# Attention row sums from a column of ones in the padded values, division by query rows

**Trace summary.** How to read it: one execution, slowest core, us unless ns; L and a number is a source line. 1 busy time by engine, 2 the same in 40 slices (tenths; PEclk the granted TensorE clock), 3 DMA queues, 4 the chain that set the end, 5 groups by cost and what they waited for, 6 DMA issues and landing times.

```text
span 3618.6 us, 141723 instructions
## 1 busy us (share of the span) xinstructions
PE 3002.0 (83%) x56486; PEld 2095.1 (58%) x56487; DVE 2335.0 (65%) x6150; ACT 1443.2 (40%) x2942; POOL 762.8 (21%) x1063
## 2 busy tenths in 40 slices
PE   3999985899998998999997799992999994008994
PEld 2777764677773445777743566661677764006773
DVE  5777779677776776777743677777677776202223
ACT  3444444444443334444442344446344434002331
POOL 1333310333320000000001222220000003574553
PEclk9999995899999998999988899996899995558997
DMA  7233232222240000000000111112000001112214
GB/s 198 75 75 75 73 91 76 54 47 45 45 128 1 0 0 14 9 10 9 9 1 0 23 18 18 17 28 88 19 20 20 20 20 47 39 37 71 72 46 151
DMA packets 245531, 161.61 MB, mean 45 GB/s; under 512 B 102868, under 2 KB 219514, under 8 KB 244358
## 3 DMA queue, kind: packets, MB, share of 16 engines
q1 hardware_dynamic: 236166, 145.67, 15.4%
q0 software_dynamic: 9216, 13.88, 1.2%
HBM read 107.89 MB, written 56.82 MB: 46 GB/s over the span
## 4 chain that ended last, share of the span: by engine, by line
PE 76%; DVE 9%; issue 5%; POOL 4%; ACT 2%; SPq 2%; DMA 1%; ACTq 0%; DVEq 0%; POOLq 0%
PE ps L573 9%; PE ps L582 9%; PE ps L550 8%; PE ps L516 5%; PE ps L521 5%; PE ps L704 5%; PE ps L824 4%; PE ps L834 4%; PE ps L490 4%; PE ps L544 3%; PE ps L592 3%; POOL slots L1763 3%; PE ps L491 2%; PE ps L496 2%; DVE rec L1288 2%
## 5 line engine op out<-in xcount | busy, mean ns | idle before, releaser
L1257 DVE TENSOR_REDUCE negmax<-ps 128x4 f32<-128x480 f32 (+1 forms) x1280 | 787.4, 656 | 297.9 <-PE ps L521 297.9
L900 ACT ACTIVATE ex<-ps 120x1024 f32<-120x1024 f32 (+1 forms) x640 | 620.4, 1021 | 340.4 <-PE ps L560 340.4
L889 ACT ACTIVATE qk<-ps,qbias 128x128 f32<-128x128 f32 x320 | 117.6, 368 | 771.2 <-PE ps L491 771.2
L1707 POOL TENSOR_SCALAR ffb<-ffb 128x480 bf16<-128x480 int32 (+1 forms) x128 | 232.4, 1816 | 727.3 <-PE ps L560 605.9
L550 PE MATMUL ps<-qk 32*120 32x128 f32 (+1 forms) x10240 | 377.5, 285 | 0.6 <-issue 0.6
L573 PE MATMUL ps<-ex,vpad 120*32 120x128 f32 (+1 forms) x10240 | 347.1, 276 | 1.1 <-issue 1.1
L582 PE MATMUL ps<-ex,onesp 120*32 120x128 f32 (+1 forms) x10240 | 346.4, 276 | 0.0
L550 PEld LDWEIGHTS ps<-qk 32*120 32x120 f32 (+1 forms) x10240 | 314.3, 183 | 22.4 <-issue 0.7
L1237 DVE SCALAR_TENSOR_TENSOR qk<-ps,cols,cpack 128x480 f32<-128x480 f32 (+1 forms) x320 | 231.7, 724 | 128.8 <-ACT qk L889 127.2
L582 PEld LDWEIGHTS ps<-ex,onesp 120*32 120x32 f32 (+1 forms) x10240 | 261.4, 110 | 69.9 <-issue 69.8
L573 PEld LDWEIGHTS ps<-ex,vpad 120*32 120x32 f32 (+1 forms) x10240 | 260.7, 110 | 41.4 <-issue 1.6
(11 more groups left out here) (224 smaller groups left out, 5092.9 us busy)
## 6 DMA issues: line engine op xcount, KB each, us to landing
ffb<-b_dram SPq DMA_DIRECT2D x256, 90.0 KB, 2.2
ctx_sb<-in_ctx SPq DMA_DIRECT2D x256, 60.0 KB, 1.8
ffb<-in_mask SPq DMA_DIRECT2D x256, 60.0 KB, 2.0
slots<-xw SPq DMA_DIRECT2D x1, 10560.0 KB, 30.9
h_all<-slots SPq DMA_DIRECT2D x40, 264.0 KB, 2.8
z<-xw SPq DMA_DIRECT2D x1, 8192.0 KB, 24.9
b_dram<-bparts SPq DMA_DIRECT2D x64, 90.0 KB, 1.8
w_sb<-in_L_W SPq DMA_DIRECT2D x2, 2048.0 KB, 10.2
```

The lines of the kernel that those rows point to most:

```text
L900: act.activation(ex[0:nk, j, c * 1024:(c + 1) * 1024], b_ps[c][0:nk, :], ACT.Exp).then_inc(S["e_ready"], 1)
L1257: dve.tensor_reduce(negmax[:, j, HG * g:HG * g + HG], a_ps[g % 2][:, 0:HG * nk].rearrange("p (a n) -> p a n", a=HG), AX.X, ALU.max, negate ...
L1707: pool.tensor_scalar(mask4[:, j, :, :].rearrange("p c n -> p (c n)"), raw[:, j, :, :].rearrange("p c n -> p (c n)"), 0.0, MASKED, ALU.is_e ...
```

**Starting point.**

- median of 3 runs: 3623.54 us (3618.13 to 3624.65)
- the profiled execution: 3620.76 us, its span 3618.6 us
- TensorE busy: 3002.0 us, 83% of the span
- VectorE busy: 2335.0 us, 65%
- ScalarE busy: 1443.2 us, 40%
- POOL busy: 762.8 us, 21%

**Computes.**

```python
q = (query @ Wq.T + bq) * d ** (-0.5)
k = key_ @ Wk.T + bk
v = value @ Wv.T + bv
q, k, v = heads(q), heads(k), heads(v)               # b, h, s, d
scores = einsum('bhqd,bhkd->bhqk', q, k) + bias      # distances, a mask or a causal mask, by layer
attn = softmax(scores, axis=-1)                      # layer 3: p / (sum(p) + 1e-06)
out = einsum('bhqk,bhkd->bhqd', attn, v)
return out.transpose(0, 2, 1, 3).reshape(b, sq, e) @ Wo.T + bo     # layer 3: no Wo
```

**Change tried.** The heads are laid out anew on the host: weights and biases of queries, keys and values are put in another order of heads, so that two heads (k) with 16 columns each share a 32-column strip, in two halves (b). `vpad` has, for each head, 8 columns of values, a column of ones and 7 zeros. One pass, `values`, then gives numerators and sums at once, in two blocks of 128 columns in `back`; `onesp` and `denominators` go.

ScalarE copies that result to SBUF (`copy_values`). TensorE multiplies it with `pick9`, which picks the nine columns of each head and turns the result to query rows (`by_row`: two matmuls, 72 moving columns each). VectorE takes the reciprocal of 16 sums per row and multiplies the 128 numerators with them, so the quotient lies queries by features. Where an output projection follows (stages 0, 1, 2 and 4) TensorE transposes it back (`turn_out`) and ScalarE copies the transpose (`copy_out`) before `project_out`; in stage 3 it is added to `x` as it is.

The order changes with it. On TensorE `turn_max` moves into the middle of the products L550; `turn_out` stands between them and `less_max`; `project_v` goes ahead of `turn`; `project` no longer follows the denominators but the second half of the scores, and waits there for `x_done` and `vpad_ready`; `by_row` comes last; `values` waits for `o_ready` and `oT_ready`. On VectorE `divide` goes ahead of `keys`, `values_in` is done one item ahead and, with `new_stats`, stands ahead of the last two maxima. On ScalarE `copy_out` stands ahead of the exponentials and `copy_values` behind `copy_turned`.

Left out of the diff below: names of semaphores, the constant `pick9` (ones that pick column e of head m from row 16 m + e), and the host's new order of heads.

```diff
...
         ffb = sb("ffb", [P, 2, NH * P], BF16)
-        rec = sb("rec", [P, 2, P])
+        rec = sb("rec", [P, 2, NH])
+        pv_sb = qk[:, 0:2, P:3 * P]
+        o_sb = qk[:, 0:2, 3 * P:4 * P]
...
-        num_ps, den_ps, v_ps = (back[:, k * P:(k + 1) * P] for k in range(3))
+        v_ps = front[:, 2 * P:3 * P]
+        pv_ps, oT_ps, tr_ps = back[:, 0:2 * P], back[:, 0:P], back[:, 2 * P:2 * P + NH * (DH + 1)]
...
@@ -543,8 +547,9 @@
                                 mine = bank(g).rearrange("p (a n) -> p a n", a=HG)[:, :, 32 * m:32 * m + 32]
                                 pe.matmul(mine, bias4(j, part)[of, m, :], bc(identb[of, of], HG),
                                           start=part == 0 and m == 0, stop=False, skip_group_check=True)
-                    turn_max(I)
                     for k in range(HG):
+                        if k == 2:
+                            turn_max(I)
                         for g in range(NG):
                             of = slice(g * 32, g * 32 + 32)
                             pe.matmul(bank(g)[:, k * P:(k + 1) * P], kblk[of, j, k * nk:(k + 1) * nk], qs[of, j, :],
@@ -561,70 +566,83 @@
                                            start=False, stop=True, skip_group_check=True)
                     mm.then_inc(S["b_ready"], 1)
 
-                def numerators(I):
+                def values(I):
 
                     t, j = I
                     pe.wait_ge(S["vpad_ready"], nth("vpad_ready", s, num(I)))
                     pe.wait_ge(S["e_ready"], nth("e_ready", s, num(I), 2, 2))
-                    for k in range(HG):
-                        for g in range(NG):
-                            of = slice(g * 32, g * 32 + 32)
-                            h = g * HG + k
-                            pe.matmul(num_ps[of, :], vpad[0:nk, j, k, of], ex[0:nk, j, h * P:(h + 1) * P],
-                                      start=k == 0, stop=k == HG - 1, skip_group_check=True)
-
-                def denominators(I):
-                    t, j = I
-                    for k in range(HG):
-                        for g in range(NG):
-                            of = slice(g * 32, g * 32 + 32)
-                            h = g * HG + k
-                            mm = pe.matmul(den_ps[of, :], onesp[0:nk, k, :], ex[0:nk, j, h * P:(h + 1) * P],
-                                           start=False, stop=k == HG - 1, skip_group_check=True)
+                    for b in range(2):
+                        for k in range(2):
+                            for g in range(NG):
+                                of = slice(g * 32, g * 32 + 32)
+                                h = g * HG + 2 * b + k
+                                mm = pe.matmul(pv_ps[of, b * P:(b + 1) * P], vpad[0:nk, j, 2 * k + b, of],
+                                               ex[0:nk, j, h * P:(h + 1) * P], start=b == 0 and k == 0, stop=k == 1,
+                                               skip_group_check=True)
                     mm.then_inc(S["pv_ready"], 1)
 
+                def by_row(I):
+
+                    t, j = I
+                    pe.wait_ge(S["pvs_ready"], nth("pvs_ready", s, num(I)))
+                    for b in range(2):
+                        mm = pe.matmul(tr_ps[:, b * 72:b * 72 + 72], pv_sb[:, j, b * P:(b + 1) * P], pick9,
+                                       start=True, stop=True)
+                    mm.then_inc(S["tr_ready"], 1)
+
+                def turn_out(I):
+                    t, j = I
+                    pe.wait_ge(S["o_ready"], nth("o_ready", s, num(I)))
+                    pe.transpose(oT_ps, o_sb[:, j, :], ident).then_inc(S["oT_out"], 1)
+
                 def project_out(I):
                     t, j = I
-                    pe.wait_ge(S["o_ready"], nth("o_ready", s, num(I)))
-                    if s == 3:
-                        mm = pe.transpose(o_ps, oT[:, j, :], ident)
-                    else:
-                        mm = pe.matmul(o_ps, oT[:, j, :], wm[:, 3, :], start=True, stop=True)
-                    mm.then_inc(S["wo_ready"], 1)
+                    pe.wait_ge(S["oT_ready"], nth("oT_ready", s, num(I)))
+                    pe.matmul(o_ps, oT[:, j, :], wm[:, 3, :], start=True, stop=True).then_inc(S["wo_ready"], 1)
 
                 def body(I, has):
                     now, done, last, nxt, far = I, item(I, -2), item(I, -1), item(I, 1), item(I, 2)
                     if has(0):
                         scores_by_key(now, not has(-1))
+                    if has(-2) and s != 3:
+                        turn_out(done)
+                    if has(0):
                         less_max(now)
                     if has(1):
                         scores_by_query(nxt, False, 0)
-                    if has(-2):
+                    if has(-2) and s != 3:
                         project_out(done)
-                    if has(2):
-                        turn(far)
                     if has(0):
                         pe.wait_ge(S["vpad_ready"], nth("vpad_ready", s, num(now)))
                     if has(1):
                         project_v(nxt)
+                    if has(2):
+                        turn(far)
                     if has(-1):
-                        numerators(last)
+                        if has(-2):
+                            pe.wait_ge(S["o_ready"], nth("o_ready", s, num(done)))
+                            if s != 3:
+                                pe.wait_ge(S["oT_ready"], nth("oT_ready", s, num(done)))
+                        values(last)
                     if has(1):
                         scores_by_query(nxt, False, 1)
+                    if has(2):
+                        if has(-2) and s != 3:
+                            pe.wait_ge(S["x_done"], nth("x_done", s, num(done)))
+                        pe.wait_ge(S["vpad_ready"], nth("vpad_ready", s, num(nxt)))
+                        project(far)
                     if has(-1):
-                        denominators(last)
-                    if has(2):
-                        if has(-2):
-                            pe.wait_ge(S["x_done"], nth("x_done", s, num(done)))
-                        project(far)
+                        by_row(last)
 
                 pe.wait_ge(S["stage_go"], GO[s])
                 pe.wait_ge(S["stage_w_in"], W_IN[s])
                 turn((0, 0), True)
+                pe.wait_ge(S["xcT_ready"], nth("xcT_ready", s, 0))
+                project_v((0, 0))
                 project((0, 0))
-                project_v((0, 0))
                 scores_by_query((0, 0), True, 0)
                 scores_by_query((0, 0), True, 1)
+                pe.wait_ge(S["vpad_ready"], nth("vpad_ready", s, 0))
                 turn((0, 1))
                 project((0, 1))
                 steps(pe, body)
@@ -894,6 +912,16 @@
                     act.wait_ge(S["mT_out"], nth("mT_out", s, num(I)))
                     act.copy(mT[:, j, :], mT_ps).then_inc(S["mT_ready"], 1)
 
+                def copy_out(I):
+                    t, j = I
+                    act.wait_ge(S["oT_out"], nth("oT_out", s, num(I)))
+                    act.copy(oT[:, j, :], oT_ps).then_inc(S["oT_ready"], 1)
+
+                def copy_values(I):
+                    t, j = I
+                    act.wait_ge(S["pv_ready"], nth("pv_ready", s, num(I)))
+                    act.copy(pv_sb[:, j, :], pv_ps).then_inc(S["pvs_ready"], 1)
+
                 def exps(I, c):
                     t, j = I
                     act.wait_ge(S["b_ready"], nth("b_ready", s, num(I)))
@@ -915,10 +943,15 @@
                         scale_q(item(I, 1))
                     if has(0):
                         copy_max(I)
+                    if has(-2) and s != 3:
+                        copy_out(item(I, -2))
+                    if has(0):
                         exps(I, 0)
                         exps(I, 1)
                     if has(2):
                         copy_turned(item(I, 2))
+                    if has(-1):
+                        copy_values(item(I, -1))
                     if has(3):
                         norm_in(item(I, 3))
 
...
@@ -1179,10 +1212,10 @@
             dve.tensor_copy(onesb[:], h_all[:, 41, :])
             dve.tensor_copy(selb[:], h_all[:, 42:42 + HG, :])
             dve.memset(mparts[:], 0.0)
-            link(dve.memset(onesp[:], 0.0))
-            for k in range(HG):
-                dve.memset(onesp[:, k, k * DH:(k + 1) * DH], 1.0)
-            dve.memset(vpad[:], 0.0)
+            link(dve.memset(vpad[:], 0.0))
+            for k in range(2):
+                dve.memset(vpad[:, :, 2 * k:2 * k + 2, :].rearrange("p j b (c n) -> p j (b c) n", n=HG * DH)
+                           [:, :, :, 16 * k + DH:16 * k + DH + 1], 1.0)
...
@@ -1242,11 +1275,10 @@
                 def values_in(I):
                     t, j = I
                     dve.wait_ge(S["vproj_ready"], nth("vproj_ready", s, num(I)))
-                    by_head = "p (c k e) -> p k c e", {"c": NG, "k": HG}
```

(47 more changed lines are left out.)

26 lines of the change are left out of this document (19 added, 7 removed).

**Forecast.** TensorE was taken to bound the kernel, a loop through VectorE stage 3. Gains of 8 us (stage 0), 40 (stages 1, 2, 4) and 56 (stage 3) made 104, so 3520 us against the median; 8-in-10 range 3440 to 3600.

**Outcome.** The edit saved 2.3% of the run time.

The kernel after takes 3540.97 us (median of four runs, 3537.57 to 3541.77) against 3623.38 for the kernel before: ratio 0.9773, 95% interval 0.9757 to 0.979, 82 us less. The times leave out the few executions that ran longer at a lower granted clock (two of the six with `turn_max` early, one of the seven with the wait for the keys first). The forecast was 3520. The profiled execution of the kernel after took 3540.9 us, 79.9 under that of before, at a mean granted clock of 0.905. So direction and range were right, and 22 us of the 104 forecast did not come.

The account below looks back on a forecast made before the run.

Parts of the forecast that it names:

- the prices on TensorE: TensorE per item: denominators' pass saves 1.01 us; `by_row` adds 0.42, `turn_out` 0.36, moved `turn_max` 0.10; net -0.13.
- the moved steps: VectorE and ScalarE: reordered steps stay hidden, 16-column reciprocal takes 0.27 us; stages 1, 2 and 4 gain 40 us.
- The loop through the maxima: Second scores, maxima, `turn_max`, back to scores: 6.34 us against TensorE's 6.50, so TensorE still binds.
- the loop through the division: VectorE's division and keys, then TensorE: hidden by 0.12 us where `turn_out` runs; binds stage 3 at 6.19, gaining 56 us.
- stages 0 and 4: TensorE-bound periods of 6.94 and 6.45 us; stage 0 gains 8 us, stage 4 shares 40 with stages 1 and 2.
- TensorE's own work in stage 3: TensorE in stage 3 needs only 6.03 us per item, below VectorE's loop of 6.19.
- Edges at nothing: Sum counts 64 item periods per stage, with no term for stage ends; set-up edits put under 1 us.
- Cheap passes: Rival: inserted TensorE passes cost little, net -0.61 us per item, 210 us gained, 3414 us; chance 0.15 (under 3475).
- a reciprocal that doesn't shrink: Rival: VectorE's 16-column reciprocal still costs 0.95 us, so `turn_out` waits; 3624 us, no change; chance 0.06.
- passes in series: Rival: each of five inserted TensorE passes costs its full 0.27 us; +122 us, 3745 us; slower, chance 0.08.
- evacuation: Rival: ScalarE's extra PSUM copies show through `copy_out`'s thin cover; +51 us, 3571 us; chance 0.11 with other thin covers.

Follow-up runs that it names:

- Undoing the release alone: Kernel after with the wait for the keys moved last of the waits ahead of the first scores by query: 3510.74 us, ratio 0.97.
- both edits: Kernel after with the keys ahead of the division in stage 3 and the wait for the keys last in all stages: 3489.23 us, ratio 0.9627.

**Why the prediction was right, and where it was not.**

**Right: the prices on TensorE.** Taken: -1.01 + 0.42 + 0.36 + 0.10 = -0.13. Measured: `by_row` 0.41 in the rows and 0.42 by doubling; `turn_out` 0.41 by leaving it out; the place of `turn_max` 0.05 in stage 0; sum -0.13. `turn_out` was 0.05 low and `turn_max` 0.05 high: that the two cancel to the very figure is luck, that each came so near is not. Both were priced from leavings read elsewhere in the trace, and it was right to put them above the pass itself.

By the rule of the Trainium skill, TensorEngine Tiling (Array Packing), Key Properties, that a change of tiling mode drains the engine, with one price of 0.21 for each, the net would have been -0.26. The measured -0.13 is that of leavings read one by one; that leaving a form costs more than its pass, the run without `turn_out` bears out.

**Right: the moved steps.** The reciprocal shrank to 0.26, the division hides behind `turn_max` and half of L555, no L494 waits in the item of stage 1 shown, and stages 1, 2 and 4 gave 41 us for 40. That sum is nearer than its parts (17, 14 and 10 for about 13 each): stage 4 fell short for the reason given for stage 0 below. The loop through the maxima was forecast as no bound by a margin of 0.16; the run with `turn_max` early shows the same sum, 0.5 longer, as the bound.

**Wrong: stage 3, 20 of the 22 us.** The step that failed is the last term of the loop through the division, "0.03 + 0.20 + 0.30 + 0.21 + 0.72 + 0.06 = 1.52 to L516". The mechanism was right (the stall stands ahead of L516, now L520, and is put down to the keys), the release of the wait was mis-sized: 0.43 in place of 0.06. I had the 0.06 from L590, a line with one wait (it starts at 2213.80, and the quotient that it waits for ends at 2213.74), and put it on a line with several:

```profile
2213.45 0.29 DVE L1290 TENSOR_TENSOR oT<-ps,rec 128x128 f32<-128x128 f32 x1
```

Besides it the loop's turn on VectorE, about 0.4 in one item of four (1.76 for 1.34 above), stood in no term (mean about 0.10); the keys came 0.12 earlier than the sum said. 0.37 + 0.10 - 0.12 = 0.35; less the 0.03 by which the sum took 6.22 for the loop's 6.19, without giving a reason, 0.32 x 64 = 20 us. Undoing the release alone gave 6.20; the turn and the earlier keys cancel there.

**Wrong, small: stages 0 and 4.** 5 us for 8, and 10 for about 13. There too one L520 in four comes late behind the division and the keys, in stage 4 with a wait of 0.29 us; with both edits stage 0 has 6.94 and stage 4 6.46, for 6.94 and 6.45 in the forecast. TensorE's own work in stage 3, put at 6.03, is 5.86 with both edits: the sum took one pass off stage 1's figure where two are missing, which gives 5.93. It changed nothing in the forecast, since 6.19 was the larger.

**Edges at nothing.** The steady periods account for 82 of the 80 us between the two profiled executions, so this stands in sum. The drain of a stage is longer, though. In stage 4's end, L579 to L579:

```profile
2893.60 1.08 PE L579 MATMUL ps<-ex,vpad 128*32 128x128 f32 x32
...
2897.92 1.08 PE L579 MATMUL ps<-ex,vpad 128*32 128x128 f32 x32
```

That is 4.32 us where L573 to L573 was 3.77 (2972.35 to 2976.12): with nothing to lie beside, the copy, `by_row`, the turn and its copy stand in a row. It comes to a few us over five stages; it was read and not tried by itself.

**The rivals.** Cheap passes fall by the doubled `by_row`; a reciprocal that doesn't shrink by its own row (its price was also added up wrong: 0.13, 0.14 and 0.20 in 64 items are 30 us, not 22, which makes it about 3632); passes in series by the same doubling, which cost 0.105 a pass and not 0.27; evacuation by the doubled copy. ScalarE is busy 183.8 us of 310 in stage 1 (710 to 1020 us), 3.9 us per item where 4.0 was expected; in stage 1 it is not the bound that the Trainium skill, TensorEngine Tiling (Array Packing), PSUM Bottleneck, warns of.

**What to carry to other kernels.**

A pass that is saved on the busiest engine pays only in the stages that this engine sets; where a loop through another engine sets the period, go round that loop term by term, the release of each wait included, and price the release from a line with the same waits. Where several waits stand ahead of one instruction, put the one that is met last at the end, and look in the trace at the order in which the queue has them: this and an order of two steps on VectorE gave 52 us, more than half as much again as the change itself. Whether the order of the waits would have helped the kernel before as well was not tried. And a change of layout that adds full-array passes among tiled matmuls is to be priced with what it makes the neighbours pay: here 0.41 us for a pass of 0.11.
